# The order of TensorE's work inside a chunk of graph attention

### Which function is being tuned?

```python
q = ((x @ Wq[l].T + bq[l]) * scaling).reshape(n, H, DH)   # n = 2500, H = 8, DH = 64
k = (x @ Wk[l].T).reshape(n, H, DH)
v = (x @ Wv[l].T).reshape(n, H, DH)
scores = jnp.einsum('ehd,ehd->eh', q[tgt], k[srcidx])
m = jax.ops.segment_max(scores, tgt, num_segments=n)
p = jnp.exp(scores - m[tgt])
s = jax.ops.segment_sum(p, tgt, num_segments=n)
w = p / (s[tgt] + 1e-16)
agg = jax.ops.segment_sum(w[:, :, None] * v[srcidx], tgt, num_segments=n)
attn = agg.reshape(n, D) @ Wo[l].T + bo[l]
x = _batchnorm(x + attn, g1[l], beta1[l])
```

### What does the change do?

Before, a slot holds the transposes (chunks 1 and 3), the scores, the value matmuls, and then a step of wo where there is one. After, it holds the scores, the transposes, the step of wo, and the value matmuls. Nothing else differs.

```diff
                 for u in range(UNITS):
                     for k in range(NKC):
+                        if u + 2 < UNITS:
+                            score(u + 2, k)
                         if k in BY_PE:
                             turn_weights(u, k)
-                        if u + 2 < UNITS:
-                            score(u + 2, k)
+                        if (u % H, k) in EXTRA and u > H:
+                            output(EXTRA[u % H, k], u // H - 1)
                         if k >= LAG:
                             weigh(u, k - LAG)
                         elif u > 0:
                             weigh(u - 1, NKC - LAG + k)
-                        if (u % H, k) in EXTRA and u > H:
-                            output(EXTRA[u % H, k], u // H - 1)
                 for k in range(LAG):
```

### What does the profiler show before the change?

How to read it: one execution, slowest core, us unless ns; L and a number is a source line. 1 busy time by engine, 2 the same in 40 slices (tenths; PEclk the granted TensorE clock), 3 DMA queues, 4 the chain that set the end, 5 groups by cost and what they waited for, 6 DMA issues and landing times. The chain is left out here.

```text
span 3382.9 us, 72342 instructions
## 1 busy us (share of the span) xinstructions
PE 3016.8 (89%) x24802; PEld 2239.4 (66%) x24802; DVE 2271.7 (67%) x6951; ACT 1955.2 (58%) x3918; POOL 2149.9 (64%) x1991
## 2 busy tenths in 40 slices
PE   2368999978869999999999989989999999999985
PEld 2124665645437777777777777757777777777774
DVE  8694334332337888888888853227888888888856
ACT  0123444433337787888887821227777787878834
POOL 1687887877617777777777710007777777777734
PEclk9999999988989999999999989999999999999997
DMA  9666666545578988888888721228888988888752
GB/s 373 102 126 158 125 123 130 115 94 95 95 198 174 173 169 167 170 172 176 168 172 166 156 72 31 54 69 178 171 167 166 168 174 169 171 169 177 157 121 61
DMA packets 1297462, 496.76 MB, mean 147 GB/s; under 512 B 1237240, under 2 KB 1262865, under 8 KB 1291408
## 3 DMA queue, kind: packets, MB, share of 16 engines
q1 hardware_dynamic: 1156197, 460.22, 63.0%
q0 software_dynamic: 133120, 0.80, 4.1%
q10 hardware_dynamic: 7788, 31.21, 2.7%
HBM read 153.55 MB, written 80.48 MB: 69 GB/s over the span
## 5 line engine op out<-in xcount | busy, mean ns | idle before, releaser
L1483 DVE CUSTOM_DVE_ANT_0 prob<-s_ps,mask 125x500 f32<-125x500 f32 x1600 | 1057.4, 673 | 277.5 <-PE s_ps L1333 197.6
L1255 POOL TENSOR_TENSOR staged<-prob,staged 125x500 f16<-125x500 f32 x960 | 1066.2, 1117 | 151.7 <-ACT staged L1249 93.9
L1420 ACT ACTIVATE prob<-prob,neg_max 125x1000 f32<-125x1000 f32 (+1 forms) x960 | 954.6, 994 | 140.3 <-DVE scrap L1489 139.4
L1333 PE MATMUL s_ps<-keys,queries 128*128 128x500 f16 x3200 | 944.2, 377 | 39.7 <-DMA queries<-q_tiles 27.2
L529 POOL DMA_INDIRECT counts<-count,cell x320 | 651.9, 2037 | 253.9 <-issue 97.7
L1361 PEld LDWEIGHTS o_ps<-values,across 125*128 125x128 f16 x7680 | 503.4, 97 | 268.4 <-issue 59.8
L1361 PE MATMUL o_ps<-values,across 125*128 125x128 f16 x7680 | 586.8, 219 | 36.6 <-DMA across<-staged 36.0
L1249 POOL CAST staged<-prob 125x500 f16<-125x500 f32 x640 | 386.6, 604 | 351.1 <-ACT prob L1420 255.9
L1496 DVE TENSOR_TENSOR p_lo<-t_ps,p_hi 125x500 f16<-125x500 f32 x640 | 433.3, 677 | 65.4 <-ACT p_hi L1430 62.1
L1344 PE MATMUL t_ps<-identity,prob 125*125 125x125 f32 x2560 | 413.4, 284 | 2.8 <-ACT agg L1440 2.6
L1430 ACT CAST p_hi<-t_ps 125x500 f16<-125x500 f32 x640 | 361.4, 565 | 92.0 <-PE t_ps L1344 91.6
(11 more groups left out here) (162 smaller groups left out, 3667.9 us busy)
## 6 DMA issues: line engine op xcount, KB each, us to landing
mask<-bias_rows SPq DMA_DIRECT2D x200, 218.8 KB
counts<-xt ACTq DMA_DIRECT2D x8, 3054.0 KB, 37.4
keys<-counts SPq DMA_DIRECT2D x40, 546.9 KB
bias_rows<-edge_bias SPq DMA_DIRECT2D x20, 1093.8 KB
queries<-q_tiles SPq DMA_DIRECT2D x80, 250.0 KB, 3.9
pair_row<-pair_flat SPq DMA_DIRECT2D x40, 437.5 KB
across<-staged SPq DMA_TRANSPOSE x960, 2.9
q_tiles<-q_both SPq DMA_DIRECT2D x80, 125.0 KB, 2.9
```

Of the source, the lines that this page charges most:

```text
L1255: engine.tensor_tensor(here[0:P, BPC:2 * BPC, 0:P], prob[u % PROBS][:, k * KC:(k + 1) * KC].rearrange("p (s c) -> p s c", s=BPC), here[0:P ...
L1333: mm = pe.matmul(s_ps[n % SB][:, 0:KC], lhsT=queries_sb[b][:, at:at + 128], rhs=keys[:, h, c * KC:(c + 1) * KC], start=(part == 0), stop=( ...
L1420: act.activation(here, here, ACT.Exp, bias=neg_max[u % 4][:, :], accum_out=sums[u // H % 2][:, u % H, piece:piece + 1]).then_inc(exped, 1)
L1483: dve.tensor_tensor_reduce(out=prob[u % PROBS][:, at], in0=s_ps[n % SB][0:P, 0:KC], in1=bias[b][:, at], scale=1.0, scalar=MASKED, op0=ALU. ...
```

### How fast was the old version?

| | |
|---|---|
| median of 3 runs | 3400.14 us |
| the profiled execution | 3384.68 us, span 3382.9 us |
| TensorE matmul busy in the span | 3016.8 us (89%) |
| TensorE weight load busy | 2239.4 us (66%) |
| VectorE busy | 2271.7 us (67%) |
| ScalarE busy | 1955.2 us (58%) |
| GpSimd busy | 2149.9 us (64%) |

### What did the forecast say?

The prediction took TensorE to bound both attention stages: 26 to 38 us won from seams and steps, less 10 to 15 us given back, leaves about 22 us, so 3378 us, 8 times in 10 between 3352 and 3403 us.

### Did it help?

Run time stayed within half a per cent, down by 0.28%.

The change makes the kernel a little faster: 3384.89 us median of 20 runs (3372.43 to 3395.57) against 3395.51 us (3384.17 to 3405.08, 20 runs), a ratio of 0.9972 with a 95% interval of 0.9962 to 0.9982. By the ratio that is 9.5 us, 6 to 13; the two medians themselves lie 10.6 us apart. A second measurement, of 12 runs on another chip, gave 0.9976 (0.9962 to 0.9991).

The account below looks back on a forecast made before the run.

Parts of the forecast that it names:

- The source of the gain: Seam before four f32 transposes behind short value matmuls: first weight load not hidden, 0.05 us each; behind scores it should hide.
- what is given back: Attention stages: later transposes delay ScalarE, and a faster TensorE meets staging and DMA transposes more often; 10 to 15 us.
- TensorE's own stream: Attention matmuls: 520 seams shortened for 26 us, plus up to 12 us from 240 steps of wo and turned sums.
- the second term: 240 steps of wo and turned sums, moved from behind value matmuls to behind scores: up to 12 us at 0.05 us each.
- the rival that would make the kernel slower, 3422 us: 36 late transposes each push 0.42 us through ScalarE to staged weights: 48 us lost against 26 gained; slower had chance 0.15.
- The prediction's first step: TensorE bounds both attention stages, busy 296.87 of 300 us; an order helps only by shortening its stream or few waits.

### Why was the prediction right in direction and too large in size?

The forecast was 3378 us from 3400, 22 us faster, in a range from 3352 to 3403 us. The measured median is 3384.89 us and lies in the range; the gain is 9.5 us (6 to 13), less than half of the one forecast. That the time came within 7 us of the forecast is in part luck: the kernel before measured 3395.51 us in the 20 runs beside the change, 4.6 us less than the median of three runs from which the forecast was taken. The source of the gain was right, and one term of the sum, what is given back, was too small.

In what follows a unit is one head of one tile of nodes, and steady attention is units 5 to 155 of the 160 of each layer.

**TensorE's own stream: right.** The prediction read from two places of the trace that four f32 transposes behind short value matmuls take 0.49 us and behind a long matmul 0.44 us, counted 520 such seams for 26 us, and added up to 12 us for the steps of wo, if they paid the same. Measured: 522 seams of 53 ns and 152 of 57 ns, together 36 us; the page shows 26.7 us less busy matmul time. (The two small steps that turn the sums won only some 5 ns each, and only steps with wo count, so the second term is 9 and not 12 us.) That the cause is the first weight load, left bare behind a short matmul, is seen in the traces: behind a value matmul the load starts only 54 ns ahead of the first transpose, and the second transpose follows after 160 ns; behind a score matmul it starts 208 ns ahead, and the second follows after 110 ns. It was also put to the test: two more 128-column matmuls ahead of the transposes, at 240 places, brought the four from 435 back to 486 ns, though everything else of the order stayed. The Trainium skill, page "TensorE: Matmul & The Clock Gate", section "Step-by-step: what each phase is for", says that the next weights load while the present matmul runs. The traces agree, and show how much is hidden: an f32 weight load shows as 188 to 190 ns against 97 to 100 ns for f16, a value matmul takes 56 ns from start to start and a score matmul 212 ns, and only behind the longer one had the load ended before the first transpose began.

**What is given back: too small.** The prediction took 10 to 15 us back, for ScalarE, which must wait for transposes that now come 0.42 us later, and for TensorE, which would meet the DMA transposes more often. It was 24 to 30 us: TensorE's idle time in steady attention rose from 34.3 us to 64.1 and 58.7 us in two traces. This is the term that failed. It was read from a mean over 600 us, in which TensorE waited 3.8 us for DMA transposes, and the mean hid that the slack is uneven. At heads 4 to 6 of a tile the DMA transposes of chunk 0 land 2.6 us or more (median) ahead of use before the change; at head 0 they landed 0.04 us ahead, on the mean, already before the change. There the transpose is issued behind the load of the next tile's queries and takes 4.2 us to land, against 2.76 us (median) at head 6. After the change it lands 0.6 us too late, and TensorE waits 28.7 and 27.0 us (two traces) at this one place, against 9.5. Head 3 gave back another 6 to 8 us.

**Why it is late there: half foreseen.** The forecast's worry was that ScalarE would pass on the 0.42 us by which the transposes start later; at its worst, with every late one passed on in full, this was the rival that would make the kernel slower, 3422 us. The 0.63 us by which the lead at head 0 fell (how long before use its transpose lands) are made up, in the mean of two traces, of 0.09 us of a shorter TensorE stream, 0.20 us of later exponentials, and 0.34 us in staging, issue and flight. So the chain that feeds TensorE came later far more than TensorE came sooner. The step that sets it is SyncE's issue: it issues the transpose right behind the query load, and the load right behind the last transpose of head 7, for which ScalarE's cast ends 0.6 us later than before the change. With the transposes put between the two score matmuls, half as late, that cast ended 0.3 us later, and the lead came back by 0.2 us. ScalarE, which had idled 0.55 us ahead of the exponentials of this unit, now idles 0.15 us: it has little reserve left there. This went in the direction of the rival with 3422 us, but never at its price.

**The main cause of the outcome.** Thirty-six microseconds left TensorE's stream, because the first f32 weight load of 522 sets of transposes and of 152 steps of wo is now hidden behind a long matmul. In the traces 24 to 30 us came back as TensorE's waits, 17.5 and 19.2 us (two traces) of them ahead of one chunk at head 0 of each tile, because the chain through ScalarE, staging, SyncE and the DMA transpose got about 0.5 us later and had no slack there. The 6 to 12 us left are the measured 9.5 us.

The prediction's first step, that TensorE bounds both attention stages, holds only for part of the heads. The same 39 us of extra matmuls cost 39 us at heads 2, 3 and 4 and only 24 us at heads 7, 0 and 1, and TensorE's gaps in the traces were 63.6 and 42.2 us. Nor does time saved where TensorE sets the pace count in full: with the old order put back at heads 7, 0 and 1 alone, the stream was still 23 us shorter than before, nearly all of it at heads 2 to 6, and the kernel was 8 us faster (0.9977 of before). From head 5 until the last slot of the next tile's head 1 there are no steps of wo, and a shorter stream runs into the DMA transpose of head 0 and, soon behind it, into the time in which VectorE divides the sums and reads no scores. These limits stand close together. With the query load moved from head 0 to head 4, the wait at head 0 went from 28.7 to 0.4 us, the waits for score banks rose from 15.3 to 30.2 us, 10 us of waits came up at head 4, and the time stayed (0.9980 of before). With the value matmuls a slot later the waits changed their places (60.4 us in all) and the time was 0.9987.

**What stays open.** How much of the loss is the late transposes and how much the short stream can't be told by time: undoing half of the lateness, or undoing the order at heads 7, 0 and 1 alone, moved the waits by 4 to 13 us and the median within its interval. That the balance of 36 us won and 24 to 30 us given back explains the 9.5 us rests on one trace of before and two of after. No run took the waits away and gave the lost time back. Nor was VectorE's division taken out of the way, so that it is the next limit is read from one kernel's trace, not shown by removing it.

### What carries over to other kernels?

Order matmuls so that the first f32 weight load of a set stands behind a long matmul; the seam can be read from starts in the trace, and its count times its size is what the engine's stream wins. Before booking it as time, look at the slack of every wait by its place in the period, not at its mean: a transfer that landed just in time at one head in eight took back about half of the 36 us won. When a wait is removed and the time stays, look in the same trace for the next wait behind it, and add known work at two places to see where the engine paces.

### What did the runs show that was not expected?

- A step of wo won as much as the transposes, 57 ns, though it has eight matmuls of 111 ns and only its first stands behind a short one.
- Removing 28 us of waits at one place, from an engine that is busy for 97% of the stretch, gave no time that the intervals show, as most of the idle time came up again ahead of the scores and at the place to which the load was moved.
- Extra work at heads 2 to 4 cost its full 39 us, yet about 23 us saved at heads 2 to 6 gave only 8 us: what an engine pays for more work at a place is not what it gains from less.
- ScalarE's wait for the maxima fell from 42.8 to 12.0 us in 600 us though VectorE's work was the same. An engine's waits on its own producer were the sign of its reserve, and the later transposes used it up: with the transposes put between the two score matmuls, half as late, this wait was 31.6 us.
